# A fused attention and feed-forward block on eight cores: W_o's weight chain regrouped, token halves moved into K1, the residual product moved ahead of the last sums, unread products added on TensorE

## The edit

1. In the projection, VectorE's four low halves of the third token load (block 2) move from between the rotations of Q to behind those of the first three K1 products. GpSimd adds the parts of a rotation before it takes the low half of the product before, and no longer after it.
2. W_o's chain has one multiplication on GpSimd for each chunk and no longer two (the scale goes into the sign on VectorE), and its low half is made by GpSimd and no longer by VectorE; the casts of feed-forward weights in the last group come two steps earlier.
3. The residual product stands ahead of the last row sums, and the W_o products of the first three groups no longer wait for anything of the last; only the last six wait for the last y.
4. TensorE gets products that nobody reads: 6 at the end of the projection, 12 at the start of the feed-forward ahead of the transposes, 5 behind them.
5. The moments of the first layer norm are made for one tile of tokens after the other (statistics, mean and variance, epsilon), and no longer step by step for both.

```
 # projection, POOL
+                    if u is not None:
+                        add_parts(u)
                     if pending is not None:
                         low(pending)
-                    if u is not None:
-                        add_parts(u)
...
 # projection, PE, last
                 turn_back(3)
+
+                for _ in range(6):
+                    nc.tensor.matmul(ps[:, TURN_BANK, :], k_hi[:, 0, 0:P], k_hi[:, 0, :], start=True, stop=True)
...
 # projection, DVE
                     if before is not None:
                         swap_and_cosine(before)
-                        kind, _, g = PRODUCTS[r - 1]
-                        if kind == "q":
-                            low_tokens(3, g)
                     for m in units[:half]:
                         take_max(m)
                     if before is not None:
                         by_sine(before)
+                        for k in {("k", 1, 0): (0,), ("k", 1, 1): (1,), ("k", 1, 2): (2, 3)}.get(PRODUCTS[r - 1], ()):
+                            low_tokens(3, k)
...
 # attention
-                                              for later in (-2, -1, 1, 4, 5))
+                                              for later in (-2, -1, 1, 7, 8))
-CAST_AT = {(G - 1) * NJ + 7 + 2 * n: n for n in range(4)}
+CAST_AT = {(G - 1) * NJ + 5 + 2 * n: n for n in range(4)}
...
 # attention, POOL: quantise, and the low half that DVE made before
-                    nc.gpsimd.tensor_tensor(quant, quant, w_scale[:, n % 2, :], ALU.mult).then_inc(scaled, 1)
-                    pool.wait_ge(scaled, n + 1)
-                    pool.wait_ge(sign_done, n + 1)
-                    nc.gpsimd.tensor_tensor(quant, quant, w_sign[:, n % 2, :], ALU.mult).then_inc(quant_done, 1)
+                    nc.gpsimd.tensor_tensor(w_abs[:, n % 2, :], w_abs[:, n % 2, :], w_sign[:, n % 2, :],
+                                            ALU.mult).then_inc(quant_done, 1)
+
+                def low_weights(n):
+                    pool.wait_ge(w_hi_done, n + 1)
+                    nc.gpsimd.tensor_tensor(wo_lo[:, n, :], w_abs[:, n % 2, :], wo_hi[:, n, :].bitcast(F32),
+                                            ALU.subtract).then_inc(w_lo_done, 1)
...
 # attention, DVE: scale_and_mask
-                    nc.vector.tensor_scalar(w_scale[:, n % 2, :], sum_bank(n), 1.0 / QGRP,
-                                            W_EPS, ALU.mult, ALU.max).then_inc(scale_done, 1)
-                    dve.wait_ge(scale_done, n + 1)
-                    nc.vector.scalar_tensor_tensor(w_abs[:, n % 2, :], w_abs[:, n % 2, :], 2.0, w_scale[:, n % 2, :],
-                                                   ALU.mult, ALU.is_gt).then_inc(mask_done, 1)
+                    nc.vector.scalar_tensor_tensor(w_sign[:, n % 2, :], sum_bank(n), W_EPS, w_sign[:, n % 2, :],
+                                                   ALU.max, ALU.mult).then_inc(signed, 1)
+                    nc.vector.scalar_tensor_tensor(w_abs[:, n % 2, :], sum_bank(n), W_EPS, w_abs[:, n % 2, :],
+                                                   ALU.max, ALU.is_lt).then_inc(mask_done, 1)
...
 # attention, PE, behind the last values
-                sums(G - 1)
...
                 pe.wait_ge(exp_done, NE)
-                pe.wait_ge(w_lo_done, KC)
                 pe.wait_ge(io_loaded, 16 * (w_ffn.shape[0] + 3))
                 for t in range(QT):
                     nc.tensor.matmul(ps_o[:, t, :], ident[:], x_res[:, t, :], start=True, stop=False)
-                for k in range(G):
+                sums(G - 1)
+                pe.wait_ge(w_lo_done, KC)
+                for k in range(G - 1):
                     pe.wait_ge(y_lo_done, k + 1)
                     for t in range(QT):
-                        tok = slice(t * P, (t + 1) * P)
-                        for n, (yp, wp) in enumerate(((y_hi, wo_hi), (y_lo, wo_hi), (y_hi, wo_lo))):
...
+                        out_products(k, t)
+                pe.wait_ge(y_lo_done, G)
+                for t in range(QT):
+                    out_products(G - 1, t)
...
 # feed-forward, PE
+                def idle_products(count):
+
+                    tile = weights("gate", 0)
+                    for _ in range(count):
+                        nc.tensor.matmul(ps[:, 7, :], tile[:, 0, :], early[0][:, 0:C], start=True, stop=True)
...
+                idle_products(12)
                 for t in range(QT):
                     turn(t)
+                idle_products(5)
...
 # feed-forward, DVE
-                moments(range(QT), lambda i: (ps_o[:, i, :], None))
+                for t in range(QT):
+                    moments([t], lambda i: (ps_o[:, i, :], None))
```

More of the change, by code:

```diff
@@ L716, with attention_program @@
 ABS_AT, SIGN_AT, QUANT_AT, HIGH_AT, LOW_AT = ({e + later: n for e, n in SUM_AT.items()}
-                                              for later in (-2, -1, 1, 4, 5))
-CAST_AT = {(G - 1) * NJ + 7 + 2 * n: n for n in range(4)}
+                                              for later in (-2, -1, 1, 7, 8))
+CAST_AT = {(G - 1) * NJ + 5 + 2 * n: n for n in range(4)}
 TAIL_AT = {2 * n + 2: EARLY + n for n in range(NS - EARLY)}
-def attention_program(nc, parts, scales, s_down, w_ffn, x_own, v_all, tail_rows, mask, ident16, ones, k_slots,
+def attention_program(nc, parts, scales, s_down, w_ffn, x_own, v_all, tail_rows, mask, ident16, ones, mean_of, k_slots,
                       q_stack, wo_hi, wo_lo, y_hi, y_lo, w_i8, x_res, s_gu, s_dn, early, w_raw, ident, ps_all, k_loaded, q_loaded, wo_loaded, io_loaded):
@@ L741, in attention_program @@
         inv, y = sb("inv", [P, TQ], F32), sb("y", [P, 2, TQ], F32)
-        w_abs, w_scale, w_sign = (sb("w_" + n, [P, 2, C], F32) for n in ("abs", "scale", "sign"))
+        w_abs, w_sign = (sb("w_" + n, [P, 2, C], F32) for n in ("abs", "sign"))
         ps, ps_o = ps_all[:, 0:2 * S3, :], ps_all[:, 0:QT, :]
@@ L751, in attention_program @@
             sem("sums_ready"), sem("inverted"), sem("y_done"), sem("y_hi_done"), sem("y_lo_done"))
-        abs_done, sign_done, sum_ready, scale_done, mask_done = (
-            sem("abs_done"), sem("sign_done"), sem("sum_ready"), sem("scale_done"), sem("mask_done"))
-        scaled, quant_done, w_hi_done, w_lo_done = sem("scaled"), sem("quant_done"), sem("w_hi_done"), sem("w_lo_done")
+        abs_done, sign_done, mean_ready, signed, mask_done = (
+            sem("abs_done"), sem("sign_done"), sem("mean_ready"), sem("signed"), sem("mask_done"))
+        quant_done, w_hi_done, w_lo_done = sem("quant_done"), sem("w_hi_done"), sem("w_lo_done")
         def sum_group(n):
@@ L790, in quantise @@
                 def quantise(n):
-                    quant = w_abs[:, n % 2, :]
+                    pool.wait_ge(signed, n + 1)
                     pool.wait_ge(mask_done, n + 1)
-                    nc.gpsimd.tensor_tensor(quant, quant, w_scale[:, n % 2, :], ALU.mult).then_inc(scaled, 1)
-                    pool.wait_ge(scaled, n + 1)
-                    pool.wait_ge(sign_done, n + 1)
-                    nc.gpsimd.tensor_tensor(quant, quant, w_sign[:, n % 2, :], ALU.mult).then_inc(quant_done, 1)
+                    nc.gpsimd.tensor_tensor(w_abs[:, n % 2, :], w_abs[:, n % 2, :], w_sign[:, n % 2, :],
[4 more added lines that the diff above has]
+                                            ALU.subtract).then_inc(w_lo_done, 1)
                 def low(g):
@@ L806, in _ @@
                         quantise(QUANT_AT[e])
+                    if e in LOW_AT:
+                        low_weights(LOW_AT[e])
                     g, i = divmod(e, NJ)
@@ L844, in values @@
                     if i == 0 and g:
-                        pe.wait_ge(scale_done, sum(v < e for v in SUM_AT))
+                        pe.wait_ge(signed, sum(v < e for v in SUM_AT))
+                        pe.wait_ge(mask_done, sum(v < e for v in SUM_AT))
                     for h in range(HG):
@@ L860, in sums, with mean_magnitudes @@
                     last.then_inc(sums_ready, 1)
-                def sum_magnitudes(n):
+                def mean_magnitudes(n):
                     pe.wait_ge(abs_done, n + 1)
-                    at_least(pe, scale_done, n)
+                    at_least(pe, signed, n)
+                    at_least(pe, mask_done, n)
                     at_least(pe, y_done, sum_group(n))
-                    nc.tensor.matmul(sum_bank(n), ones[:], w_abs[:, n % 2, :], start=True,
-                                     stop=True).then_inc(sum_ready, 1)
+                    nc.tensor.matmul(sum_bank(n), mean_of[:], w_abs[:, n % 2, :], start=True,
+                                     stop=True).then_inc(mean_ready, 1)
                 for e in range(LEAD):
@@ L876, in _ @@
                         if e in SUM_AT:
-                            sum_magnitudes(SUM_AT[e])
+                            mean_magnitudes(SUM_AT[e])
                     for e in range(pair, pair + LEAD):
@@ L881, in _, with out_products @@
                         sums(pair // NJ - 1)
```

(38 more changed lines are left out.)

## The computation

```
def _ternary_dequant(w):                      # groups of 128 along the input
    scale = clip(mean(|wg|), 1e-8)
    wn = wg / scale
    q = where(wn > 0.5, 1, where(wn < -0.5, -1, 0))
    return q * scale

q, k, v = x @ tern(w_q).T, x @ tern(w_k).T, x @ tern(w_v).T     # 16 heads of 32
q, k = rope(q), rope(k)
y = softmax(causal(q @ k.T * 32**-0.5)) @ v
x = layernorm(x + y @ tern(w_o).T)

gate = silu((x @ w_gate) * s_gate)            # w_*: int8, 512 x 2048 and 2048 x 512
up = (x @ w_up) * s_up
x = layernorm(x + ((gate * up) @ w_down) * s_down)
```

## The kernel as it stood

| | before |
|---|---|
| median of 3 runs | 320.19 us (319.49 to 320.77) |
| profiled execution: its time | 321.99 us |
| its span on the slowest core | 319.9 us (cores: 315.5 to 319.9) |
| PE busy | 279.5 us, 87% |
| DVE busy | 216.7 us, 68% |
| ACT busy | 134.3 us, 42% |
| POOL busy | 115.5 us, 36% |
| moved by DMA | 44.41 MB |

### Its profile

One profiled execution on the slowest core, in us unless ns is written; L12 is line 12 of the kernel. 1 busy time (PEld: TensorE's weight loads), 2 busy tenths in 40 slices (PEclk: granted clock), 3 DMA queues, 4 the chain that ended last, 5 costly groups with the idle time before them and its releaser, 6 DMA issues. The chain is left out here.

```text
span 319.9 us, 5303 instructions; the slowest of 8 cores (315.5 to 319.9 us)
## 1 busy us (share of the span) xinstructions
PE 279.5 (87%) x1988; PEld 212.9 (67%) x1988; DVE 216.7 (68%) x334; ACT 134.3 (42%) x223; POOL 115.5 (36%) x109
## 2 busy tenths in 40 slices
PE   0899999929999999999979979989896949999980
PEld 0377677827777777777855666767674639999970
DVE  0697568657799899985465996898998154641115
ACT  2885571245320121345362644567562056333220
POOL 2389174766730088671001230311410012432223
PEclk9999999987999999999975977999999878999996
DMA  6926704574899224699594389999200000000001
GB/s 121 355 82 129 200 2 132 197 235 155 251 265 262 82 101 188 178 258 385 138 241 112 116 242 254 265 237 239 56 0 2 0 0 2 0 2 1 2 0 66
DMA packets 15001, 44.41 MB, mean 139 GB/s; under 512 B 1952, under 2 KB 2464, under 8 KB 13216
## 3 DMA queue, kind: packets, MB, share of 16 engines
q1 hardware_dynamic: 14976, 44.07, 49.1%
HBM read 29.38 MB, written 14.68 MB: 138 GB/s over the span
## 5 line engine op out<-in xcount | busy, mean ns | idle before, releaser
L949 DVE TENSOR_TENSOR at_acc<-at_probs,at_acc 128x960 f32<-128x960 f32 (+14 forms) x60 | 48.5, 809 | 4.0 <-ACT at_probs L925 0.2
L925 ACT ACTIVATE at_probs<-ps 128x1024 f32<-128x1024 f32 (+7 forms) x64 | 38.4, 624 | 26.5 <-PE ps L833 25.8
L655 DVE TENSOR_TENSOR pj_run_max<-ps,pj_run_max 128x960 f32<-128x960 f32 (+14 forms) x60 | 39.9, 689 | 6.9 <-PE ps L446 6.3
L399 PE MATMUL ps<-xt_hi,wk_hi 128*128 128x512 f32 x64 | 29.6, 462 | 6.3 <-issue 6.3
L330 POOL TENSOR_TENSOR pj_rotated<-pj_rotated,pj_turned 128x512 f32<-128x512 f32 (+1 forms) x20 | 23.5, 1175 | 30.1 <-DVE pj_turned L643 30.1
L399 PE MATMUL ps<-wv_hi,xt_hi 128*128 128x512 f32 x64 | 30.0, 468 | 0.7 <-DVE wv_lo L612 0.7
L794 POOL TENSOR_TENSOR at_w_abs<-at_w_abs,at_w_scale 128x512 f32<-128x512 f32 x4 | 5.7, 1417 | 66.1 <-DVE at_w_abs L957 66.1
L1220 DVE SCALAR_TENSOR_TENSOR v_all<-ps,s_gu,v_all 128x256 f32<-128x256 f32 x16 | 7.7, 484 | 31.7 <-PE ps L1123 30.1
L441 PE MATMUL ps<-pj_q_diag,pj_k_hi 128*128 128x256 f32 (+8 forms) x100 | 27.6, 343 | 0.9 <-DVE pj_run_max L655 0.6
L1099 POOL TENSOR_TENSOR ff_fuse_lo<-v_all,ff_fuse_hi 128x256 fp32r<-128x256 f32 x16 | 15.0, 937 | 37.0 <-ACT ff_fuse_hi L1175 37.0
L534 ACT ACTIVATE pj_k_hi<-pj_rotated 128x512 fp32r<-128x512 f32 x16 | 10.1, 634 | 43.3 <-POOL pj_rotated L330 43.3
(11 more groups left out here) (161 smaller groups left out, 665.6 us busy)
## 6 DMA issues: line engine op xcount, KB each, us to landing
parts<-pj_k_hi SPq DMA_DIRECT2D x32, 256.0 KB, 5.4
parts<-pj_k_lo SPq DMA_DIRECT2D x16, 256.0 KB, 6.0
xt_hi<-parts SPq DMA_DIRECT2D x5, 768.0 KB, 10.9
xt_lo<-parts SPq DMA_DIRECT2D x5, 768.0 KB, 13.0
v_all<-w_t SPq DMA_DIRECT2D x12, 256.0 KB, 8.5
x_raw<-x_t SPq DMA_DIRECT2D x6, 512.0 KB, 8.2
w_i<-w_ffn SPq DMA_DIRECT2D x4, 768.0 KB, 12.3
wk_hi<-parts SPq DMA_DIRECT2D x3, 768.0 KB, 11.3
```

The source lines that it names most:

```text
L399: last = nc.tensor.matmul(to, lhs, rhs, start=(k == 0 and n == 0), stop=(k == KC - 1 and n == 2))
L655: nc.vector.tensor_tensor(there, here, there, ALU.max).then_inc(max_taken, 1)
L925: nc.scalar.activation(to, here[:, :, :, seen(e)], ACT.Exp, scale=SCALE).then_inc(exp_done, 1)
L949: nc.vector.tensor_tensor(a, p, a, ALU.add).then_inc(added, 1)
```

## A guess before measuring

TensorE was taken to set the pace, its stalls and lower clock being what can be won: 7.6 + 3.5 + 2.4 + 0.3 = 13.8 us, so 306.4; with about 1 us kept back, 307.5 us, range 303.5 to 313.5.

## On the chip

Faster: a run takes 5.9% less time than it did.

The changed kernel takes 301.28 us (median) where the kernel before takes 320.48: a ratio of 0.9407, with a 95% interval from 0.9378 to 0.9436.

What follows compares the result with a forecast made beforehand.

Steps and rivals of the forecast that it cites:

- the other three places: K1, end of attention and feed-forward, where TensorE sets the pace; with the moments by tile they sum to 13.8 us.
- W_o's weight chain: In attention: the shorter chain runs beside the stream and was given nothing.
- The six unread products before attention: At the end of the projection: a cost within the about 1 us kept back.
- the 1 us kept back: Held off the 13.8 us sum for the six products before attention and for waits that move.
- K1: Projection: with low halves moved, K1 starts about 4.8 us earlier and keeps the clock, 2.8 us more; together 7.6 us.
- End of attention: Residual fits into TensorE's wait, 18 W_o products run while the last y is made, six follow: 3.5 us earlier.
- Feed-forward: Its start: 12 products fill the 3.47 us stand and the lower clock, costing 2.4 us, goes; moments by tile 0.3 us.
- the moments by tile: First layer norm's moments made tile after tile: 0.3 us.
- The way in which it could have been slower: K1's lead lost in attention's key transfers, unread products at half speed, residual delaying last sums: about 323 us; slower 0.04.

## Looking back

### Why the prediction was too cautious

The direction was right, the time not: 307.5 us was forecast and 301.28 measured. The main cause of what was missed is attention, which became 8.9 us shorter and had been given nothing; the terms at the other three places add up to about 11 us (5.9 + 3.8 + 1.6), against 13.8 forecast. So the forecast was not as near as its number: 2.5 us too much at these places hid a part of what was left out.

**W_o's weight chain: the step that failed.** The prediction said that the shorter chain runs beside the stream and is worth nothing. It does not run beside it: its high halves stand in ScalarE's order between the exponentials. In the kernel before, ScalarE waited 9.2 us in four waits for GpSimd's second multiplication, TensorE waited up to 1.8 us at a time behind the exponentials, and the granted clock was 0.73 to 0.92 from 160 to 200 us; in the changed kernel there is no such wait and the clock is 1.00. With the old chain put back alone the kernel took 308.94 us, 7.1 us more than the changed kernel. A stand of 2.06 us behind ScalarE's wait was back on all cores; on four of eight 15 to 19 us at half speed followed, and attention was again as long as in the kernel before (81.9 to 83.5 us, against 73.7 to 73.9 with the new chain). On the four others, with some 3.6 us at half speed, it was 3 us longer. That is the main cause of the gain beyond the forecast, and 7.1 of the 19.2 us. Both signs stood in the profile of before: ScalarE's wait for GpSimd in the list of waits, and the clock of 0.73 in the busy time by stretch.

The later place of the halves is not enough by itself. With only the high and low halves moved three steps later in the kernel before, ScalarE's wait was gone and six cores were 311 to 314 us long, where the kernel before has 315.5 to 319.9; but a stand of 1.4 us remained on all eight, two of them still ran 17 us at half speed behind it, and the time stayed at that of before (ratio 1.0001). How much the one multiplication less and the low half on GpSimd each add was not measured.

**The six unread products before attention.** They were put down as a small cost, part of the 1 us kept back. They fill the 1.7 us stand there, leave 0.45 us of it, and give about 1.9 us: without them alone the kernel took 303.18 us (its interval just overlaps that of the changed kernel), with 3.3 to 10.3 us at half speed on seven cores.

**K1: the size held up to V2, the cause only in part.** The prediction said that the third tokens' low halves on VectorE hold K1 back and that moving them gives 7.6 us. V2 did start 7.6 us earlier on the slowest core (6.5 us on the mean of the eight cores). But with the tokens moved back alone the kernel took 303.24 us, which its interval does not tell from the changed kernel, and attention started no later. The wait had a second way out, in GpSimd's order: with the sums of the rotations ahead of the low halves, ScalarE came to the third tokens' high halves sooner, and VectorE waited 1.89 us for them and not 5.12. With the tokens moved and GpSimd's old order the stand before K1 was short too, 0.2 to 1.6 us, so the way that the prediction saw is a real one; but the kernel took 304.98 us, 4.0 us more, for a new stand of 3.0 us in V2. So of the two edits it is GpSimd's order that the changed kernel's time needs (neither was put alone into the kernel before); the moved tokens save 1.3 us before K1 and lose 1.5 us in V2, where VectorE is needed for the maxima. V2 to the first scores became 1.7 us longer, and so 5.9 us, and not 7.6, arrived at attention on the slowest core. The prediction looked for a conflict with V2's need of the tokens, and not with VectorE's other work there.

**End of attention: right, as read from the two timelines.** The residual in the wait and the 18 products ahead of the last y were forecast at 3.5 us; from the last sums to the last W_o product it is 9.32 us before and 5.92 after, 3.4 us less.

**Feed-forward: the mechanism right, the size a little high.** Forecast 2.7 us; the timelines show 0.4 us before the first product and 1.6 us behind it, in which the moments by tile are not told apart from the unread products. Without the 17 unread products alone the stands of 3.2 and 1.5 us came back, the clock was 0.76 over the next 8 us, and the feed-forward was again 57.4 to 57.8 us long from its first product, against 56.1.

**The way in which it could have been slower did not come about.** The unread products ran at full speed (12 in 2.98 us), and transfers of keys held up TensorE in the changed kernel's attention on two cores, by 0.75 and 0.3 us.

The Trainium skill's page "TensorE: Matmul & The Clock Gate" (Part 1, What's actually happening) says of the clock that "the default state is throttled, and activity releases the throttle". The traces agree: every half-speed stretch read here, up to TensorE's last product, began in a stand of TensorE or less than 2 us behind one, and where stands were filled with unread products there was none.

Not settled is why the same stand costs one core little or nothing and another up to 19 us at half speed. No run here shows it, and which cores are hit changes from one execution of a kernel to the next. It makes the gain from one stand taken away uncertain from core to core, while the slowest core sets the time.

### What to carry to other kernels

Work that runs "beside" the main stream still stands in the order of some engine of that stream: look in the list of waits for what that engine waits for, and price the stand of TensorE behind it together with the half clock that may follow, since on eight cores the slowest one sets the time. When two edits remove one wait, undo each alone; here the one that the prediction priced was not the one that the time needed. A short stand that cannot be removed can be filled with unread products (about 1.9 us and 1.7 to 2.2 us here), as long as they end before the data that follow them.

### What the runs showed of the hardware that was not expected

The same stand has different effects. Without the six unread products, all cores stood 1.73 us at the start of attention, and the half-speed stretch behind it was 0, 3.3, 7.0 or 10.3 us long; with the old chain, 2.06 us on all cores were followed by about 3.6 us on four of them and by 15 to 19 us on the other four. A stand of 0.83 us near the end of the first group, which all cores of the changed kernel have with nothing behind it, was followed by some 3.4 us at half speed on one core of the run with GpSimd's old order. And 7.0 us at half speed at the start of attention cost only 2.4 us; that other engines set part of the pace there is the likely reason, and was not tested.

A VectorE operation that meets one of GpSimd's can wait for it. In the changed kernel, VectorE's copy and GpSimd's low half of W_o; then such a copy of the kernel before, with GpSimd idle:

```profile
179.24 1.78 DVE L961 COPY at_acc<-at_probs 128x1024 f32<-128x1024 f32 x1
...
178.68 1.79 POOL L801 TENSOR_TENSOR wv_lo<-at_w_abs,wv_hi 128x512 fp32r<-128x512 f32 x1 [2.15 <-ACT wv_hi L926]
```

```profile
190.19 0.69 DVE L946 COPY at_acc<-at_probs 128x1024 f32<-128x1024 f32 x1
```

The copy ends 0.55 us after GpSimd's operation ends at 180.47; before, the same copy took 0.69 us. The Trainium skill's page "SBUF — State Buffer" (SBUF: two separate sides) says that VectorE and GpSimd share a pair of ports under an exclusive lock, held for the whole instruction, on which the other fully blocks; it says this of VectorE operations that use both pairs of ports, or that have two inputs in SBUF while GpSimd reads there. The rows of the changed kernel agree with it. So moving an operation from VectorE to GpSimd does not free VectorE of all of it.
